# Attention and adapter products on both column halves, shorter VectorE chains, and a new order, in a four-layer transformer kernel

## The edit

The first product of the attention (`attW`) writes its 64 result rows per 128 tokens to partitions 0 to 63 for the first 128 tokens and to 64 to 127 for the second, and the two alternate. Tanh, bias and the second product follow that layout. The adapter's first product writes sequences alternately to the two halves. The softmax is no longer multiplied by its reciprocal sum: the reciprocal goes into the router's logits and into ScalarE's copy of the pooled rows. Pairs of small VectorE operations in the router become one, and the copies of positions and gates (`fetch` and its tiles) are gone. `dense` lets the chains of the first two groups and of the first plan run with no other thread between their links. The expert row counts are written at the start of the last plan of a batch, and the clearing of padding rows waits for these, while its result is waited for at the batch's first tile of that plan. The expert weights of the offset product load in four pieces, and the init products are split in smaller steps. The order strings of all engines are new. Constants are laid out to suit; the diff leaves these and the strings out.

```diff
-SURE = [STILE[c] + 2 * n * QT // TILE - (EXP - 1) for c, n in enumerate(SUPERS)]
+SURE = [TFIRST[BLOCK[SFIRST[c + 1] - 1]] for c in range(NSB)]
...
-NLATE = 16 * 3
+NLATE = 16 * (2 + EXP)
...
         n = self.base + self.n
-        yield
+        if not self.dense:
+            yield
...
+def dense(ch, thread, first):
+
+    def run(n):
+        steps_ = thread(n)
+        while True:
+            ch.dense = n < first
+            try:
+                next(steps_)
+            except StopIteration:
+                return
+            finally:
+                ch.dense = False
+            yield
+
+    return run
...
-                sp.wait_ge(E["plan"], BLOCK[SFIRST[c + 1] - 1] + 1)
+                sp.wait_ge(E["ends"], c + 1)
...
-                sp.dma_start(moe2[:, :], t["moe_w2"]).then_inc(s_late, 16)
...
+            def product_weights(e):
+
+                yield
+                cols = slice(e * NFB * D, (e + 1) * NFB * D)
+                sp.dma_start(moe2[:, cols], t["moe_w2"][:, cols]).then_inc(s_late, 16)
...
-                yield from ch.spaced(v.reciprocal(st[:, T1], st[:, T1]))
-                for u in range(TT):
-                    ins = v.tensor_scalar(SM[:, u * P:(u + 1) * P], SM[:, u * P:(u + 1) * P], st[:, T1][:, one(u)], None,
-                                          ALU.mult)
-                ins.then_inc(E["a_en"], 1)
+                v.reciprocal(st[:, T1], st[:, T1]).then_inc(E["a_en"], 1)
...
-                ins = v.tensor_tensor(l3, ap(A1, 0, [[EXP, TT], [1, EXP]]), ap(brB, 0, [[0, TT], [1, EXP]]), ALU.add)
+                for u in range(TT):
+                    ins = v.scalar_tensor_tensor(lg[:, LG + u * EXP:LG + (u + 1) * EXP], A1[:, u * EXP:(u + 1) * EXP],
+                                                 st[:, T1][:, one(u)], brB[:, :], ALU.mult, ALU.add)
...
-                for u in range(TT):
-                    a = ap(lg, LG + u * EXP, [[0, EXP], [1, EXP]])
-                    b_ = ap(lg, LG + u * EXP, [[1, EXP], [0, EXP]])
-                    v.tensor_tensor(ap(lg, GTc + 16 * u, [[EXP, EXP], [1, EXP]]), a, b_, ALU.is_gt)
-                    ins = v.tensor_tensor(ap(lg, EQ + 16 * u, [[EXP, EXP], [1, EXP]]), a, b_, ALU.is_equal)
-                yield from ch.spaced(ins)
+                a = ap(lg, LG, [[EXP, TT], [0, EXP], [1, EXP]])
+                b_ = ap(lg, LG, [[EXP, TT], [1, EXP], [0, EXP]])
+                pairs = lambda off: ap(lg, off, [[EXP * EXP, TT], [EXP, EXP], [1, EXP]])
+                v.tensor_tensor(pairs(GTc), a, b_, ALU.is_gt)
+                yield from ch.spaced(v.tensor_tensor(pairs(EQ), a, b_, ALU.is_equal))
...
-                for k in range(2):
-                    ins = v.tensor_scalar(lg[:, OH + 8 * k:OH + 8 * (k + 1)], lg[:, RK:RK + 8], float(k), None, ALU.is_equal)
+                ins = v.tensor_tensor(ap(lg, OH, [[8, 2], [1, 8]]), ap(lg, RK, [[0, 2], [1, 8]]), ap(cst, C_TILE, [[1, 2], [0, 8]]),
+                                      ALU.is_equal)
...
-                for name in SCAT:
-                    after(dve, E[name], 32 * (q - 1))
-                v.tensor_copy(pos[par][:, :], lg[:, PF:PF + 2 * TT]).then_inc(E["a_pos"], 1)
-                v.tensor_copy(PS[:, bass.ds(q * 2 * TT, 2 * TT)], lg[:, PF:PF + 2 * TT]).then_inc(E["m_rows"], 1)
+                v.tensor_copy(PS[:, q * 2 * TT:(q + 1) * 2 * TT], lg[:, PF:PF + 2 * TT]).then_inc(E["a_pos"], 1)
...
+                if final:
+                    v.tensor_copy(plan[:, PN_Z + EXP * c:PN_Z + EXP * (c + 1)], run[:, :]).then_inc(E["ends"], 1)
...
-            def fetch(q):
-
-                yield
-                after(dve, E["m_comb"], q)
-                dve.wait_ge(E["m_rows"], q + 1)
-                dve.wait_ge(E["m_gat"], q + 1)
-                v.tensor_copy(gat[:, :], GP[:, bass.ds(q * 2 * TT, 2 * TT)])
-                v.tensor_copy(posb[:, :], PS[:, bass.ds(q * 2 * TT, 2 * TT)]).then_inc(E["m_ids"], 1)
...
-            weave("vector", front=each(front, q_), attend=each(attend, q_), rows=each(fetch, q_), back=each(back, q_),
-                  last=each(last, ONES), twin=each(last, TWINS), plan=each(make_plan, range(NBK)), experts=each(evict, range(GT)),
+            weave("vector", front=each(dense(ch, front, 2), q_), attend=each(dense(ch, attend, 2), q_), back=each(back, q_),
+                  last=each(last, ONES), twin=each(last, TWINS), plan=each(dense(ch, make_plan, 1), range(NBK)), experts=each(evict, range(GT)),
...
-                s.activation(AT[0:ADIM, 0:QT], A1[0:ADIM, 0:QT], ACT.Tanh, bias=attb[0:ADIM, :]).then_inc(E["a_tanh"], 1)
+                s.activation(AT[:, :], A1[:, 0:P], ACT.Tanh, bias=attb[:, :]).then_inc(E["a_tanh"], 1)
...
-                    s.copy(C1[:, u * D:(u + 1) * D], A1[:, D:2 * D]).then_inc(E["a_rc"], 1)
+                    if u == 0:
+                        act.wait_ge(E["a_en"], q + 1)
+                    s.activation(C1[:, u * D:(u + 1) * D], A1[:, D:2 * D], ACT.Identity,
+                                 scale=st[:, 2 * TT + u:2 * TT + u + 1]).then_inc(E["a_rc"], 1)
...
-                    ins = s.activation(A2h[0:ADIM, a * S:(a + 1) * S], B2[0:ADIM, a * S:(a + 1) * S], ACT.Relu,
-                                       bias=A2[0:ADIM, (a + 1) * L2W - 1:(a + 1) * L2W])
+                    own = slice(a % 2 * ADIM, (a % 2 + 1) * ADIM)
+                    ins = s.activation(A2h[0:ADIM, a * S:(a + 1) * S], B2[own, a // 2 * S:(a // 2 + 1) * S], ACT.Relu,
...
-                    last = te.matmul(A1[0:ADIM, 0:QT], attW[:, d * ADIM:(d + 1) * ADIM], XTA[:, d * QT:(d + 1) * QT],
-                                     start=(d == 0), stop=(d == NDB - 1))
+                    for u in range(TT):
+                        te.matmul(A1[u * ADIM:(u + 1) * ADIM, 0:P], attW[:, d * ADIM:(d + 1) * ADIM],
+                                  XTA[:, d * QT + u * P:d * QT + (u + 1) * P], start=(d == 0), stop=(d == NDB - 1),
+                                  skip_group_check=True)
...
-                te.matmul(A1[:, 0:QT], attv[0:ADIM, :], AT[0:ADIM, 0:QT], start=True, stop=True).then_inc(E["a_score"], 1)
-                yield
-                pe.wait_ge(E["a_en"], q + 1)
+                for u in range(TT):
+                    last = te.matmul(A1[:, u * P:(u + 1) * P], attv[:, u * P:(u + 1) * P], AT[:, :], start=True, stop=True)
+                last.then_inc(E["a_score"], 1)
+                yield
+                pe.wait_ge(E["a_exp"], q + 1)
...
-                    o = B2[0:ADIM, a * S:(a + 1) * S]
+                    h, u = a % 2, a // 2
+                    o = B2[h * ADIM:(h + 1) * ADIM, u * S:(u + 1) * S]
...
-                    yield
-                    if ri == 0:
-                        pe.wait_ge(s_late, NLATE)
                     for ob in range(NDB):
+                        yield
+                        if ri == 0 and ob == 0:
+                            pe.wait_ge(s_late, NLATE)
...
-                    if i % NFB == 0:
+                    if i % 4 == 0:
...
```

More of the change, by code:

```diff
@@ new lines @@
+        "wwwfwafwwwwwwfwafwfawafwwfaaaawafwwwwfwcwwfwwwwawfwfwfwawwawfwwfwawwfwwwwfwfaaawfffaawfwpwfwwfwfwffcfwwwwwwwffwf"
+        "fwffwwwwwwwfwwwwfawafwfwfffawawwwwfwawfawawafawfawfaawwwwfwfawaeaaaawacawawaawffwfwfwffwwwwwfawawfwwwaawwfwfwfff"
+        "awawfawfawaefawfaawcffawfawaaaawawawawapawffwfpwfwffwwwpwfapwawpwfpwwapwapefpwfpfwpwaffpwfapwawawfawawfaawfafawa"
+        "aaawcawawfawfawaewwffwffwffwwwwwawawefwwawafwwfwfwfwaffwafawawawawfaaewcfawfawaaaafwwafwafawapaepwpffpwfpwfpwffp"
+        "wpwwpwpwpwpapafpwpwpwwawafwwfwafwafeaffwabafabaawawawaaaafwwwfawfafafwfawwabwbwbwbwbwffwfefwfwwfwwbbfbawawfwwclw"
@@ new lines @@
+        "lawlaflwlfwfffwwawabawabfabwabfalaabaeaaaawawfawfawfapalwlfwlflpwwpwpwpwpcpwpwfflfefwffwpbpwpwplpwflalflawwflfwf"
+        "wffwwwfwwfawaewlwfwfwafwafwafawawacaawawawaaaawffwfwfwafafwawaeawlwlwlflwlwwwwwwfawafwfwfffwwawafewwfwwwalawafaw"
+        "afawaafwwwwwfwfwcaeawaaaawafafawalafwflflfwlwwefwpwfwwpwlwawawfwfpwfpwaffeafwpwfwpwpwlpwalafalfeaflapwapfaapfpwp"
+        "wwwwwwwawafaaaafwfawafwafalafwwwcefwwwlwfwawafbfwbfffwaawwwwfwwwfawacawaebfbfawbffawwbaafwbawawaaaawafafawafpafw"
+        "ffpwppwpwbbpwbapwapepwlflawlaplwlfwpwpwfawfapfawffawfawaaawlwfwbwbfbwbeblfawlffalwlfaaaawawawcawawlawwbwwffwlfel"
@@ new lines @@
+        "fwlflfwlwwwwwfawawwwlwawafwlwlflwlfwlfffwwbafabaeawawawlaawawawcaaaawwlwlflwlwfwfafawawapawpepwpwlfpbfpbpwpbwpbp"
+        "wlpblflpflpfwfpwfpfwplwwwelfawawfwwwwawawfbfwfffwwabawwabafawaeaawlaflawlaflaaaawlfawfacawawfwfwwwwwwwfflfwfwfbw"
+        "bwlbelblfwlbwwwawlawfwwawflawlwlwblwfawfawflffaeawfawawafawlwfwfwafwawaaaawfcawfawawwapawepwpwpwpwpwppwpffpwfwfw"
+        "ffwwpcwlwwplpwlalwalewfawawwwfwwwfawafwafffwawawfawweaawfwawafaaaawffwwwwwwwwcwewwwfwfwwaawawawawffffffelfafafef"
+        "wfffwwawawwwwfwalflawalwaleafawaafwffwfawaaaaawawaaapelapppffpfpfpflplpwlpwlfpwfpwafalpwwwcwflfwfwffwbafbawafawa"
@@ new lines @@
```

(94 more changed lines are left out.)

92 lines of the change are left out of this document (8 added, 84 removed).

## The program it belongs to

```python
x = x + L0_ffn(L0_cond(x, shift, angle))   # images warped; ternary MLP 256-1024-256
x = x + L1_ffn(L1_cond(x, kind))           # attention pooling, then 4 experts, top 2
x = x + L2_ffn(L2_cond(x, language))       # adapter, layer norm, frequency matrix
x = x + L3_ffn(L3_cond(x, category))       # a matrix per sequence, ternary gated MLP
# x is 128 sequences x 64 tokens x 256, f32
def L1_cond(hidden, W1, b1, v, kind):
    scores = tanh(hidden @ W1 + b1) @ v                  # W1: 256 x 64
    masked = where(mask, scores[:, None, :], -1e30)      # mask by the sequence's kind
    p = softmax(masked)
    return (p @ hidden) / cnt[..., None]                 # cnt: tokens in the mask
def L1_ffn(x, w1, b1, w2, b2, wr, br):
    top, idx = top_k(x @ wr + br, 2)                     # logits of 4 experts
    gates = softmax(top)
    y = gelu(x @ w1[e] + b1[e]) @ w2[e] + b2[e]          # 256-1024-256 an expert
    c = gelu(b1) @ w2 + b2
    return sum(gates * (y[idx] - c[idx] + c.sum()))
def L2_cond(x, language, W1, b1, W2, b2, gamma, beta):
    h = relu(x @ W1[language] + b1[language])            # W1: 256 x 64 a language
    return layernorm(x + h @ W2[language] + b2[language], gamma, beta)
```

## Where the time went without the edit

| what | value |
|---|---|
| time, median of 3 runs | 2135.2 us (2131.78 to 2138.63) |
| the profiled execution, and its span | 2133.7 us, 2131.9 us |
| TensorE (PE) busy | 1923.9 us, 90% |
| VectorE (DVE) busy | 1722.5 us, 81% |
| ScalarE (ACT) busy | 1505.0 us, 71% |
| GpSimd (POOL) busy | 1035.9 us, 49% |
| DMA | 369.16 MB, mean 173 GB/s |

### Profiler output for the unedited kernel

The page is one execution under the profiler, slowest core; times in us unless marked ns, Lnnn a source line. Parts: engine busy times, 40 slices in busy tenths (PEclk is TensorE's granted clock), DMA queues, the critical chain, the costliest instruction groups (busy, mean ns, idle before and its releaser), DMA issues. The chain is left out here.

```text
span 2131.9 us, 43579 instructions
## 1 busy us (share of the span) xinstructions
PE 1923.9 (90%) x11400; PEld 1501.9 (70%) x11400; DVE 1722.5 (81%) x8011; ACT 1505.0 (71%) x2609; POOL 1035.9 (49%) x1092
## 2 busy tenths in 40 slices
PE   2555798899999999998999999999999999999876
PEld 1222577688788778787778777777777887888553
DVE  4999898899989899889999899998976544343785
ACT  3555565677867788766788888888788776656654
POOL 2657566656566645566766455646522222111330
PEclk9755799999999999999999999999999999999998
DMA  7355566656557665545665655666554546455561
GB/s 264 94 147 185 181 198 178 196 164 186 164 156 233 194 187 176 152 142 165 173 201 163 203 155 167 173 192 183 182 182 160 181 147 219 143 163 169 163 201 44
DMA packets 310209, 369.16 MB, mean 173 GB/s; under 512 B 126626, under 2 KB 257095, under 8 KB 298572
## 3 DMA queue, kind: packets, MB, share of 16 engines
q1 hardware_dynamic: 280860, 297.89, 45.7%
q0 software_dynamic: 28672, 68.21, 11.2%
q10 hardware_dynamic: 432, 0.27, 0.0%
HBM read 277.04 MB, written 80.79 MB: 168 GB/s over the span
## 5 line engine op out<-in xcount | busy, mean ns | idle before, releaser
L1343 POOL DMA_INDIRECT w_win<-in_windows,w_idx x512 | 546.9, 1068 | 429.9 <-DMA w_win<-in_windows,w_idx 217.2
L1762 PE MATMUL bank<-moe_w,moe_hidden_T 128*128 x2336 | 572.9, 386 | 5.3 <-DVE moe_y L1181 2.9
L1746 PE MATMUL bank<-moe_xT,moe_w_tile 128*128 128x256 f32 (+1 forms) x2624 | 572.5, 362 | 3.5 <-ACT moe_xT L1503 3.4
L939 DVE TENSOR_TENSOR w_prod<-w_win,w_hat 128x36 f32<-128x36 f32 x4096 | 498.1, 219 | 20.9 <-DMA w_win<-in_windows,w_idx 11.7
L1746 PEld LDWEIGHTS bank<-moe_xT,moe_w_tile 128*128 128x128 f32 x2624 | 456.5, 192 | 69.5 <-issue 8.5
L1762 PEld LDWEIGHTS bank<-moe_w,moe_hidden_T 128*128 128x128 f32 x2336 | 429.6, 192 | 68.7 <-issue 16.1
L1520 ACT ACTIVATE moe_hidden_T<-bank,moe_b 128x256 f32<-128x256 f32 (+1 forms) x656 | 259.0, 448 | 172.9 <-PE bank L1746 168.8
L1375 POOL DMA_INDIRECT moe_y_back<-moe_out_sorted,rows_back x128 | 131.4, 1027 | 310.5 <-DVE rows_back L1191 224.9
L1361 POOL DMA_INDIRECT moe_in_sorted<-c,rows x128 | 142.9, 1116 | 87.7 <-issue 46.1
L1520 ACT ACT_TABLE_LOAD x107 | 137.3, 1283 | 48.2 <-PE bank L1746 45.9
L1265 DVE SCALAR_TENSOR_TENSOR hidden_back<-bank,back_stats,hidden_back 128x512 f32<-128x512 f32 x112 | 83.5, 746 | 69.0 <-ACT hidden_back L1561 67.7
(11 more groups left out here) (316 smaller groups left out, 3718.3 us busy)
## 6 DMA issues: line engine op xcount, KB each, us to landing
moe_w_tile<-in_moe_w SPq DMA_DIRECT2D x82, 1024.0 KB, 5.4
L_cond_W<-in_L_cond_W SPq DMA_DIRECT2D x112, 256.0 KB
adapters<-in_adapter SPq DMA_DIRECT2D x128, 192.5 KB
moe_out_sorted<-zero_row SPq DMA_DIRECT2D x18, 1024.0 KB
gamma_beta<-in_gamma_beta SPq DMA_DIRECT2D x128, 128.0 KB
moe_x<-moe_in_sorted SPq DMA_DIRECT2D x64, 256.0 KB
moe_out_sorted<-moe_y SPq DMA_DIRECT2D x64, 256.0 KB
w_win<-in_windows,w_idx POOLq DMA_INDIRECT x512
```

Of the source, the lines that this page charges most:

```text
L939: ins = v.tensor_tensor(out3, win, hy, ALU.mult)
L1343: gp.indirect_dma_start(out=V[:, g_ * WLEN:(g_ + 1) * WLEN], out_offset=None, in_=t["windows"], in_offset=bass.IndirectOffsetOnAxis(ap=idx ...
L1746: last = te.matmul((H0, H1)[r % 2][:, (f % FPU) * TILE:(f % FPU) * TILE + width(n)], W1[n % 3][:, d * F + f * P:d * F + (f + 1) * P], XT[: ...
L1762: last = te.matmul(Y[:, u * D:(u + 1) * D], hT[:, (f % (2 * FPU)) * TILE + u * P:(f % (2 * FPU)) * TILE + (u + 1) * P], ap(moe2, weight + ...
```

## Measured

Change in run time: -1.3%.

The changed kernel takes 2104.4 us in the median (2102.25 to 2107.73) where the kernel before takes 2134.4; the ratio of the two is estimated at 0.9866, 95% interval 0.9846 to 0.9885, so 28.6 us less (the two medians alone are 30.0 us apart). The text goes by the ratios. Timed again later, with the experiments, the ratio was 0.9873 (0.9841 to 0.9906).

A forecast was written before the change was run, and what follows sets the result against it. The prediction took TensorE to bound the middle and late kernel, with the first 400 us different. From 2135 us it took 10 for the attention, 4 for the adapter and 10 at the start: 2111 us, range 2085 to 2136.

The forecast's parts named there:

- The attention's product: Attention's first product on TensorE: using both column halves saves 0.28 to 0.38 us a group over 32 groups, taken as 10 us.
- The adapter's product: Adapter's sixteen records on TensorE, probably paced by weight loads: the other half gives 0 to 0.5 us a group, taken as 4 us.
- The 10 us at the start: Before 400 us, where TensorE has idle time: less VectorE work and the split load of expert weights give about 10 us.
- The new order: New order, and new place for clearing padding rows: cost or give a few us each, set to zero.
- off the path behind 400 us: VectorE's savings, the softmax normalisation and several small operations, do not shorten the time behind 400 us.
- The rival: Reordered instructions and the earlier wait for cleared rows, once per batch of six, open TensorE gaps: 2150 us; slower given 0.08.

## Looking back

### Why the prediction was right

The prediction was 2111 us, range 2085 to 2136; the change took 2104.4. The direction and the main cause were right; the parts of the sum were not.

**The main cause: TensorE's work on the two products.** The prediction held that TensorE bounds the kernel behind 400 us and that there only work taken off it pays. With both products put back on one half and everything else of the change kept, the kernel takes 0.9986 of the time before, where the whole change takes 0.9866: 25.6 of the 28.6 us go with the two halves. From the other side, the two halves alone, put into the kernel before, take off 13.6 us. In the trace both products of a group are 0.42 us shorter, and over 32 groups the two lose 28.5 us of busy time.

**The attention's product, forecast at 10 us, was under-sized somewhat.** Two paces were used for its eight smaller records: that of a product that already alternates between the halves gave 0.38 us less a group, that of the adapter's small records 0.28; 0.42 was measured. Its busy time fell by 15.2 us, partly because the first groups run at half clock (granted clock 0.50), where the product went from 1.97 to 1.12 us. Put back alone, it costs 12.1 us.

**The adapter's product, forecast at 4 us, was mis-sized.** The prediction took its records of 64 columns to be probably paced by weight loads that the other half would not shorten. The trace shows otherwise: sixteen records take 0.73 us instead of 1.15, the same factor of 1.6 as in the attention, and the busy time falls by 13.3 us. The busy time of its weight loads falls with it, from 32.3 to 19.3 us, though one load is recorded at 137 ns after and 138 before, so the loads overlap more, too. Put back alone, the product costs 8.9 us; alone in the kernel before it was worth 3.6, within noise of nothing. The Trainium skill's page "TensorEngine Tiling (Array Packing)" says under "Key Properties" that different tiles can run weight loads and matmuls in parallel. The trace agrees, with 0.046 instead of 0.072 us a record; how much the loads and how much the matmuls give was not separated.

**The 10 us at the start did not come.** The prediction expected shorter VectorE chains and the expert weights in pieces to shorten TensorE's waits before 400 us. These grew from 136.4 to 159.4 us (150.3 in a second profile of the changed kernel), and TensorE was busy 240.5 us there (249.3) instead of 263.3. The removed and merged VectorE operations alone, in the old order, took 0.9992 of the time before (0.9970 to 1.0014) and left these waits at 135.9 us. VectorE did end many of them, but what it was late for was the layer-0 chain (25.8 us of waits on one line before, 36.3 or 27.6 after), which those operations are no part of. The change also lets this chain run without other threads between its links in the first two groups; that was not run alone, and the attention's first product starts at 123.4 us (120.5) where it started at 124.2. Nor did the load of the expert weights matter: with a wait of its own, the 16.0 us it caused became an 18.4 us wait for something that the profile does not name, and the products behind began at the same time.

**The new order, forecast at zero, gives little alone and more together with the halves.** Everything of the change but the halves: 3.0 us. The halves without the rest: 13.6. Both: 28.6. The 12 us that this is above the sum have an uncertainty of about 7 us from their three intervals, and compare kernels timed on different chips. How the new order does it is not shown. The halves bring back waits of TensorE behind 400 us in both orders: 33.2 to 46.6 us in the old one, mostly on VectorE, and 23.5 to 34.1 in the new one. What the traces do show is that the new order has 10 to 14 us fewer of these waits, with the halves or without, and that with the halves TensorE has issued 11073 records by 2000 us where it issued 10950 in the old order. The new order in turn rests on the softmax without its multiplication, which the prediction called off the path behind 400 us: with that put back the kernel loses 10 us by the spans or 20 by the ratios. TensorE's waits at the transposes then go from 7.7 to 48.6 us, and all its waits behind 400 us from 34.1 to 43.8. In the old order, where this line of waits had 8.0 us, the prediction was right: removing the same multiplication gave nothing beyond noise.

**The rival, an earlier wait for cleared rows and new gaps, 2150 us, did not happen.** With the wait back at its old tile the ratio is 0.9867, where the changed kernel, timed beside it, has 0.9873. New gaps did open before 400 us, as said above, but behind it TensorE's waits are 34.1 us (32.5) against 33.2 before.

The sum of 24 us came near the measured 28.6 by luck, since two errors cancel: 14 us forecast for the halves against 25.6, and 10 us at the start against nothing, with 3.0 us for all of the change but the halves. What stays open is which part of the rest makes the halves pay more. The strings of single engines, the uninterleaved first groups, the weights in pieces and the earlier release of the clearing were not run alone.

### What to carry to other kernels

Where TensorE is full, look for products that write 64 columns of the array: letting neighbouring matmuls alternate between the halves took 0.42 us off 1.08 and off 1.15, even at 64 streamed columns. Do not count on all of such a saving: in the order that was fitted without it, 28.5 us of busy time gave 13.6 us, as new waits opened where other engines had been just in time, and only with a new order did it give some 26. Do not judge a side engine's saving in an order that was fitted without it: the same softmax multiplication was worth nothing that could be measured in one order and 10 to 20 us in the other. Take two profiles of a kernel before reading a cause from 10 us of waits: two of the changed kernel differed by 9 us in TensorE's waits before 400 us.

### What the runs showed of the hardware

Small f32 records overlap between column halves as well as long ones: the adapter's, with 64 streamed columns, went from 0.072 to 0.046 us each, a factor of 1.58, and the attention's product from 1.08 to 0.66 us a group, 1.64; neither reaches 2. Where the granted clock was 0.50 (1.2 GHz) the attention's went from 1.97 to 1.12 us, 1.76. Those times include the pipeline behind the last matmul. The adapter's weight loads share in it: their busy time fell from 32.3 to 19.3 us, though one load is recorded at 137 to 138 ns in both.
